# Attention loop of a macaron block unrolled over its eight passes, with each engine's order rotated across the pass boundary

## The chip, the cores and the metric

The kernel runs on one core of a Trainium2 chip. The metric is the device time of one execution in microseconds; a kernel is judged by the median of its runs. The engines are named as the profile names them: PE is TensorE (matmuls), PEld its weight loads, DVE VectorE, ACT ScalarE, POOL GpSimd, and SP SyncE, whose queue issues all DMAs of this kernel.

## The reference

The input x has 4 sequences of 256 tokens with 512 channels. Half a feed-forward, an attention, and half a feed-forward are added to it in turn:

```python
x = x + 0.5 * ffn(layernorm(x))
x = x + attention(layernorm(x))
x = x + 0.5 * ffn(layernorm(x))
```

The feed-forward has ternary weights. The attention has 32 query heads in 8 groups; the four heads of a group share one key head and one value head. What matters here, per head:

```python
q, k, v = rope(h @ Wq.T), rope(h @ Wk.T), h @ Wv.T
dt = softplus(h @ Win.T + dt_bias); G = cumsum(-dt * exp(A_log), within a chunk of 128)
y = causal_decayed(q, k, G) @ (v * dt)      # decay exp(G_i - G_j), also across chunks
y = y / sqrt(mean(y * y) + eps) * gnorm_w
out = (y * silu(h @ Wg.T)) @ Wo.T           # summed over all heads
```

## The kernel before, in words

Everything is kept near float32: each operand of a large product is split into a high part in fp32r and a low part (the rest), and a product is three matmuls, high by high, high by low and low by high (three_pass, L1182 to L1188).

There are three blocks: first_half (first feed-forward, the second norm, the v projection, the dt and G statistics), attention (L897 to L1261), and second_ffn. Between blocks all engines meet.

attention is a loop of 8 passes, one for each group of heads. On every engine it is a hardware loop (Fori), and the body is a hand-written list of steps in ORDER (L852 to L865). A letter is a kind of step and the number its index within the pass:

- W0 to W3: the split of the weights of k, q, g and o. ACT writes the high part (L1053), POOL the low part (L1010), for q DVE does (L1123). The raw weights come by DMA (L887); q and o share the buffer raw_qo.
- R0 to R9: k in two halves of 512 tokens (R0, R1), then q for the four heads in two halves. PE makes the product; ACT swaps the halves of the rotation into rot_sin (L1062, L1063); POOL multiplies by sin (R, L1018); DVE multiplies by cos (C, L1128) and adds both (A, L1133); ACT takes the high part (K, L1071), DVE the low part (L, L1137). Two PSUM banks: R(n) on PE waits for C(n-2).
- S0 to S11: scores, three blocks of 128 by 128 for each of the 4 sequences, for four heads at a time. S0 waits for the low parts of k and of the first four q heads, that is for L5; S6 waits for L9.
- E and M: the decay. SP loads rows of G broadcast to all partitions (g_rows, L977), POOL adds the causal mask (M, L1031), ACT takes the exponential (E, L1088); its bias comes from head_stats, which H0 on DVE copies from stats once in each pass (L1120). P on DVE multiplies score, decay and dt (L1146).
- Y0 to Y7: prob times v on PE (L1244), sums of squares on ACT (L1100), the root on POOL (L1034, L1036), and the scaled, gated result on DVE (L1161), one PSUM bank.
- G0 to G7: the gate product (PE), tanh (ACT, L1094), the gated product (DVE, L1154). T0 to T7: transposes of the result (PE, L1251), high part (ACT, L1107), low part (DVE, L1167). O0 to O7: output product (PE), added to x on DVE (X, L1175). G and O share two banks.

PE runs, in every pass, 10 R, 8 G, 8 O, 12 S, 8 Y and 8 T. Every engine works its own list strictly in order and waits for semaphores; Signal.now and Signal.last make the values from the loop register. The lists of all engines begin and end with the pass, so R0 of a pass comes after O7 of the pass before:

```python
"tensor": "R0 R1 R2 R3 G0 R4 R5 G1 R6 R7 S0 S1 ... Y7 T5 O4 T6 O5 T7 O6 O7"
"vector": "H0 W1 C0 C1 A0 A1 L0 C2 L1 C3 A2 A3 L2 L3 C4 C5 A4 A5 L4 L5 ... T7 X6 X7"
"gpsimd": "W0 W2 R0 R1 R2 R3 M0 M1 M2 R4 R5 W3 R6 R7 Y0 ... Y7"
```

SP issues in a pass: the o weights (after q's low part is made), v, four loads of g_rows (each when its buffer of two is free), then the next pass's weights of k, q and g.

Of the kernel before, what the change touches and what calls it, by code (L numbers as in the profile page):

```python
# [847 lines left out]
def steps(text):  # L848
    return [(s[0], int(s[1:])) for s in text.split()]
# [17 lines left out]
SHARED = [p for p in ORDER["tensor"] if p[0] in "GO"]  # L867
# [29 lines left out]
def attention(nc, place, x, ident, x_hi, x_lo, stats, ins, v_dram, g_dram, v_stored, q, ternary, q_loaded):  # L897

    with ExitStack() as ctx:
        sb = place.between(((XN + 6 * KB, GATE), (AHEAD, AX_HI), (AX_HI + 16 * KB, AX_LO), (AX_LO + 16 * KB, ARENA)))  # L900
# [64 lines left out]

        @block.sync
        def _(sp):
            def this_pass(g):
                sp.wait_ge(q_lo_done.sem, q_lo_done.now(g, 1))
                ins.load(sp, raw_qo, ins.w_o, g, ld_qo)  # L970
                sp.wait_ge(y_ready.sem, y_ready.last(g, NT))
                sp.dma_start(v[:, :, :], v_dram[ds(g, 1), :, :, :].rearrange("a p k n -> (a p) k n")
                             ).then_inc(ld_v.sem, 16)
                for b in range(B):
                    sp.wait_ge(decay_done.sem, decay_done.now(g, 3 * (b - 1)) if b >= 2 else
                               decay_done.last(g, 3 * (B + b - 1)))
                    sp.dma_start(g_rows[:, b % 2, :, :],  # L977
                                 g_dram[ds(g * REP, REP), b * L:(b + 1) * L].partition_broadcast(P)
                                 ).then_inc(ld_rows[b % 2].sem, 16)
# [16 lines left out]

        @block.gpsimd
        def _(pool):
            for sg in (lo_done, sin_done, mask_done, eps_done, rinv_done):
# [5 lines left out]
            with pool.Fori(0, KVH) as g:  # L1005

                def split_lo(n):
                    name = "kqgo"[n]
# [4 lines left out]
                for what, n in ORDER["gpsimd"]:  # L1013
                    if what == "W":
                        split_lo(n)
                    elif what == "R":
                        pool.wait_ge(swap_done.sem, swap_done.now(g, n + 1))
                        pool.tensor_tensor(rot_b[:, n % 2, :], rot_b[:, n % 2, :], sin,  # L1018
                                           ALU.mult).then_inc(sin_done.sem, 1)
                    elif what == "M":  # L1020
                        b, chunk = n // 2, n % 2
                        rows = g_rows[:, b % 2, :, chunk * P:(chunk + 1) * P]
                        causal = mask.rearrange("p (h i) -> p h i", h=REP)
                        pool.wait_ge(ld_rows[b % 2].sem, ld_rows[b % 2].now(g, 16 * (b // 2 + 1)))
                        if chunk:

                            pool.wait_ge(decay_done.sem, decay_done.now(g, 3 * b) if b else decay_done.last(g, 3 * B))
                            masked = g_masked[:, :, :]
                        else:
                            masked = rows  # L1030
                        pool.tensor_tensor(masked, rows, causal, ALU.add).then_inc(mask_done.sem, 1)  # L1031
                    elif what == "Y":
                        pool.wait_ge(square_done.sem, square_done.now(g, n + 1))
                        pool.tensor_tensor(sum_eps[:, n, :], sumsq[:, n, :], eps4[:, :], ALU.add).then_inc(eps_done.sem, 1)  # L1034
                        pool.wait_ge(eps_done.sem, eps_done.now(g, n + 1))
                        pool.tensor_tensor(rinv[:, n, :], sum_eps[:, n, :], power[:, :], ALU.pow).then_inc(rinv_done.sem, 1)  # L1036

        @block.scalar
        def _(act):
            for sg in (hi_done, swap_done, qk_hi_done, tanh_done, decay_done, square_done, zhi_done):  # L1040
                sg.start(act)
# [1 line left out]
            with act.Fori(0, KVH) as g:

                def split_hi(n):
# [2 lines left out]
                    act.wait_ge(loaded.sem, loaded.now(g, count))

                    user, k = ((rot_ready, 2), (rot_ready, NR), (mul_ready, mul_at("G", NT - 1) + 1),  # L1050
                               (mul_ready, len(SHARED)))[n]
                    act.wait_ge(user.sem, user.last(g, k))
                    act.activation(w[name][0][:, :, :], raw[name][:, :, :], ACT.Copy).then_inc(hi_done.sem, 1)  # L1053

                for what, n in ORDER["scalar"]:
                    if what == "W":
                        split_hi(n)
                    elif what == "R":

                        act.wait_ge(rot_ready.sem, rot_ready.now(g, n + 1))  # L1060
                        act.wait_ge(rot_done.sem, used(rot_done, g, n, 2))
                        act.activation(rot_b[0:64, n % 2, :], rot_bank[n % 2][64:128, :], ACT.Copy)  # L1062
                        act.activation(rot_b[64:128, n % 2, :], rot_bank[n % 2][0:64, :],  # L1063
                                       ACT.Copy).then_inc(swap_done.sem, 1)
                    elif what == "K":
                        act.wait_ge(rot_done.sem, rot_done.now(g, n + 1))
                        if n == 0:
                            act.wait_ge(score_ready.sem, score_ready.last(g, 3 * B))
                        elif n == 2 + REP + 1:
                            act.wait_ge(score_ready.sem, score_ready.now(g, 3 * B // 2))  # L1070
                        act.activation(rotated(0, n), rot_a[:, n % 2, :], ACT.Copy).then_inc(qk_hi_done.sem, 1)  # L1071
# [261 lines left out]
```

## Time and profile before

| what | us |
|---|---|
| median of 3 runs | 1128.96 |
| the runs | 1127.09 to 1128.99 |
| span of the profiled execution, first to last instruction | 1123.6 |
| its own time | not listed; the runs are 3.5 to 5.4 above the span |
| attention loop on PE, R0 of pass 0 to the norm after it | 204.35 to 998.53 |

The span is what the trace covers. The views used are the page's busy times, the waits of one engine, tables of busy time by stage, and the timeline of one engine. In the timeline a matmul is longer than the distance to the next, since matmuls overlap: the distance between two starts is what counts.

### The profile page before, as it was taken

Reading aid. Unit: us, or ns where it says so; the run is one execution under the profiler, and the core shown is the slowest. Engines: PE = TensorE matmul, PEld = TensorE weight load, DVE = VectorE, ACT = ScalarE, POOL = GpSimd, SP = SyncE. Lnnn points to the kernel's source line nnn. Section 1 sums busy time; section 2 is a strip of 40 time slices with the busy share of each in tenths; the row PEclk is TensorE's granted clock in tenths of the full one; section 3 lists DMA queues with packets and bytes.
Section 4 is the critical chain, followed back from the end, with each engine's and each line's share of the span. In section 5 each row is a group of like instructions: output and inputs, shape, how many; then the busy total and the mean of one; then the engine's idle time right before and its main releaser. Section 6 shows DMA issues by size and latency. Waiting matters only on the chain. (4 is left out here: it accounts for less than half of the span.)

```text
span 1123.6 us, 17583 instructions
## 1 busy us (share of the span) xinstructions
PE 1063.9 (95%) x5234; PEld 803.5 (72%) x5234; DVE 716.3 (64%) x1339; ACT 555.3 (49%) x1465; POOL 458.4 (41%) x404
## 2 busy tenths in 40 slices
PE   4999999899999999998999999899999989989998
PEld 3444478678778877886887788688778878864443
DVE  6965521486687578768766876876686588653211
ACT  5534123575467457636745764574466457423310
POOL 1434100563464266337526633742564275214320
PEclk9999999999999999999999999999999999989999
DMA  9121043312023021202402120230202024000001
GB/s 378 82 103 62 0 150 95 117 38 86 0 93 121 0 93 28 93 0 93 121 0 93 25 96 0 93 121 0 93 19 103 0 93 150 42 1 0 1 19 57
DMA packets 36598, 77.55 MB, mean 69 GB/s; under 512 B 2112, under 2 KB 27200, under 8 KB 32480
## 3 DMA queue, kind: packets, MB, share of 16 engines
q1 hardware_dynamic: 36576, 77.28, 19.9%
q8 instruction: 11, 0.18, 0.1%
q14 instruction: 11, 0.09, 0.0%
HBM read 66.52 MB, written 10.75 MB: 69 GB/s over the span
## 5 line engine op out<-in xcount | busy, mean ns | idle before, releaser
L1018 POOL TENSOR_TENSOR rot_sin<-rot_sin,rotary_and_mask 128x512 f32<-128x512 f32 x80 | 118.8, 1497 | 87.9 <-ACT rot_sin L1063 87.8
L1146 DVE SCALAR_TENSOR_TENSOR prob<-s,head_stats,prob 128x128 f32<-128x128 f32 x384 | 105.2, 344 | 32.6 <-PE s L1186 32.5
L1133 DVE TENSOR_TENSOR rot_cos<-rot_cos,rot_sin 128x512 f32<-128x512 f32 x80 | 117.6, 1509 | 0.0
L1186 PE MATMUL r<-ax_hi,wq_hi 128*128 128x512 f32 x256 | 101.3, 396 | 11.2 <-DVE rot_cos L1128 11.2
L1034 POOL TENSOR_TENSOR sum_eps<-sumsq,eps 128x4 f32<-128x4 f32 x64 | 16.4, 257 | 230.8 <-ACT squares L1100 230.8
L1100 ACT ACTIVATE squares<-y 128x128 f16<-128x128 f32 x256 | 67.2, 276 | 74.6 <-PE y L1244 74.4
L1186 PE MATMUL j<-wo_hi,z_t_hi 128*128 128x512 f32 x256 | 103.7, 405 | 0.0
L1186 PE MATMUL j<-wg_hi,ax_hi 128*128 128x512 f32 x256 | 103.3, 403 | 0.0
L1186 PE MATMUL j<-wg_lo,ax_hi 128*128 128x512 f32 x256 | 101.1, 395 | 0.0
L1186 PE MATMUL j<-wg_hi,ax_lo 128*128 128x512 f32 x256 | 100.9, 394 | 0.0
L1186 PE MATMUL j<-wo_hi,z_t_lo 128*128 128x512 f32 x256 | 100.2, 391 | 0.0
L1186 PE MATMUL r<-ax_hi,wq_lo 128*128 128x512 f32 x256 | 99.8, 390 | 0.0
L1186 PE MATMUL j<-wo_lo,z_t_hi 128*128 128x512 f32 x256 | 99.7, 389 | 0.0
L1186 PE MATMUL r<-ax_lo,wq_hi 128*128 128x512 f32 x256 | 99.7, 389 | 0.0
L1244 PEld LDWEIGHTS y<-v,prob 128*128 128x128 f32 x768 | 95.5, 191 | 5.2
L1244 PE MATMUL y<-v,prob 128*128 128x128 f32 x768 | 95.9, 274 | 0.0
L1167 DVE SCALAR_TENSOR_TENSOR z_t_lo<-zt,gnorm,z_t_hi 128x512 fp32r<-128x512 f32 x64 | 47.9, 749 | 68.8 <-ACT z_t_hi L1107 68.8
L419 POOL TENSOR_TENSOR inner_lo_ffn<-prod_ffn,inner_hi_ffn 128x512 f32 (+1 forms) x44 | 52.0, 1183 | 90.1 <-ACT inner_hi_ffn L351 90.1
L1161 DVE SCALAR_TENSOR_TENSOR z<-y,rinv,z 128x128 f32<-128x128 f32 x256 | 72.0, 344 | 21.5 <-POOL rinv L1036 20.1
L1088 ACT ACTIVATE prob<-g_rows,head_stats 128x128 f32<-128x128 f32 x256 | 81.0, 400 | 0.2
L1062 ACT ACTIVATE rot_sin<-r 64x512 f32<-64x512 f32 x80 | 47.6, 595 | 64.7 <-PE r L1186 63.5
L375 DVE TENSOR_TENSOR prod_ffn<-u_ffn,gate_ffn 128x512 f32<-128x512 f32 x44 | 30.4, 691 | 74.5 <-PE u_ffn L303 61.1
(156 smaller groups left out, 2554.1 us busy)
## 6 DMA issues: line engine op xcount, KB each, us to landing
g_rows<-g_rows_dram SPq DMA_DIRECT2D x32, 512.0 KB, 6.8
raw_qo<-in_w_q SPq DMA_DIRECT2D x8, 1024.0 KB, 8.2
raw_g<-in_w_g SPq DMA_DIRECT2D x8, 1024.0 KB, 10.3
raw_qo<-in_w_o SPq DMA_DIRECT2D x8, 1024.0 KB, 4.9
ternary<-q SPq DMA_DIRECT2D x3, 1408.0 KB, 5.7
q<-ternary SPq DMA_DIRECT2D x3, 1408.0 KB, 8.8
v_by_head<-v_tiles SPq DMA_DIRECT2D x16, 256.0 KB, 2.3
v<-v_by_head SPq DMA_DIRECT2D x8, 512.0 KB, 5.6
```

Of the source, the lines that this page charges most:

```text
L375: dve.tensor_tensor(self.prod[:, slot, :], self.up_bank[slot][:, :], self.gate[:, slot, :], ALU.mult).then_inc(self.prod_ready.sem, 1)
L419: pool.tensor_tensor(self.inner_lo[part].rearrange("p a n -> p (a n)"), self.prod[:, slot, :], self.inner_hi[part].rearrange("p a n -> p ( ...
L1018: pool.tensor_tensor(rot_b[:, n % 2, :], rot_b[:, n % 2, :], sin, ALU.mult).then_inc(sin_done.sem, 1)
L1062: act.activation(rot_b[0:64, n % 2, :], rot_bank[n % 2][64:128, :], ACT.Copy)
L1088: last = act.activation(prob[:, b % 2, m, h, :], rows, ACT.Exp, bias=bias)
L1100: last = act.activation(junk[:, h, :], y_bank[:, h * D:(h + 1) * D], ACT.Square, scale=(4.0 / D) ** 0.5, accum_out=sumsq[:, n, h:h + 1])
L1133: dve.tensor_tensor(rot_a[:, n % 2, :], rot_a[:, n % 2, :], rot_b[:, n % 2, :], ALU.add).then_inc(rot_done.sem, 1)
L1146: last = dve.scalar_tensor_tensor(out=p, in0=s_bank[n % 2][:, h * P:(h + 1) * P], scalar=head[:, 2 * b + kc, h:h + 1], in1=p, op0=ALU.mult ...
L1161: last = dve.scalar_tensor_tensor(out=zt, in0=y_bank[:, h * D:(h + 1) * D], scalar=rinv[:, n, h:h + 1], in1=zt, op0=ALU.mult, op1=ALU.mult)
L1167: dve.scalar_tensor_tensor(out=z_lo[:, n % 2, :, :].rearrange("p h i -> p (h i)"), in0=z_bank[:, :], scalar=gnorm[:, 0:1], in1=z_hi[:, n % ...
L1186: last = pe.matmul(out, a(k)[i], b(k)[j], start=k == k_range[0] and n == 0, stop=k == k_range[-1] and n == 2)
L1244: last = pe.matmul(y_bank[:, h * D:(h + 1) * D], prob[:, b % 2, m, h, :], v[:, 2 * b + kc, :], start=m == mine[0][0], stop=m == mine[-1][0])
```

## The change

All loops over the eight passes become straight-line code. passes(engine) runs through turns -1 to 7; a step with a plus belongs to the next pass (turn + 1), so that turn -1 holds only the plus steps of pass 0, and turn 7 has none. Semaphore values are constants (until); a wait that would be for zero or less is left out, and so are the credits that the engines gave at the start. The copy H0 goes: E and P read their scalars from stats. PE's list now begins at R7; R0 to R6, G0 and G1 of the next pass stand among and behind this pass's O products. SP's loads have a list as well. The work itself is the same.

```diff
 ORDER = {
     "tensor": steps(
-        "R0 R1 R2 R3 G0 R4 R5 G1 R6 R7 S0 S1 G2 Y0 S2 S3 G3 S4 S5 Y1 T0 R8 R9 Y2 T1 G4 G5 Y3 S6 S7 T2 O0 S8 "
-        "Y4 S9 O1 S10 T3 S11 Y5 G6 G7 Y6 T4 O2 O3 Y7 T5 O4 T6 O5 T7 O6 O7"),
+        "R7 S0 S1 G2 Y0 S2 S3 R8 S4 Y1 G3 R9 S5 T0 Y2 G4 T1 G5 Y3 S6 S7 O0 S8 Y4 O1 S9 T2 S10 Y5 G6 G7 T3 S11 Y6 O2 "
+        "T4 O3 T5 R0+ R1+ Y7 R2+ O4 T6 O5 T7 R3+ O6 O7 G0+ R4+ R5+ R6+ G1+"),
     "scalar": steps(
-        "W0 W1 W2 R0 R1 K0 R2 R3 K1 W3 G0 K2 K3 R4 R5 E0 E1 K4 K5 G1 R6 R7 E2 E3 Y0 E4 G2 G3 K6 K7 E5 Y1 E6 "
-        "T0 R8 R9 Y2 E7 G4 K8 K9 G5 T1 Y3 E8 E9 T2 Y4 E10 E11 Y5 T3 G6 G7 Y6 T4 Y7 T5 T6 T7"),
+        "K1 R3 W3 K2 G0 R4 K3 R5 E1 R6 K4 K5 R7 G1 E2 Y0 E3 G2 K6 E4 E5 Y1 R8 G3 K7 T0 R9 Y2 K8 G4 T1 E6 K9 Y3 E7 "
+        "G5 E8 W0+ Y4 W1+ E9 E10 Y5 T2 E11 G6 G7 T3 Y6 T4 W2+ R0+ T5 R1+ E0+ Y7 T6 K0+ R2+ T7"),
     "vector": steps(
-        "H0 W1 C0 C1 A0 A1 L0 C2 L1 C3 A2 A3 L2 L3 C4 C5 A4 A5 L4 L5 G0 G1 C6 P0 P1 C7 A6 A7 P2 P3 Y0 P4 L6 "
-        "L7 G2 G3 Y1 T0 C8 P5 C9 A8 A9 Y2 L8 L9 G4 T1 P6 P7 Y3 G5 P8 P9 T2 Y4 X0 X1 T3 Y5 G6 G7 P10 P11 Y6 T4 "
-        "X2 X3 T5 Y7 T6 X4 X5 T7 X6 X7"),
+        "L2 A3 C4 L3 A4 C5 A5 G0 L4 L5 P0 P1 C6 C7 A6 P2 Y0 G1 L6 A7 P3 P4 G2 G3 Y1 C8 L7 T0 A8 C9 P5 Y2 A9 L8 L9 "
+        "G4 P6 T1 Y3 G5 P7 P8 Y4 X0 P9 X1 P10 T2 Y5 G6 P11 T3 G7 Y6 T4 X2 W1+ X3 C0+ T5 C1+ Y7 T6 X4 A0+ X5 A1+ T7 "
+        "X6 L0+ C2+ L1+ A2+ C3+ X7"),
     "gpsimd": steps(
-        "W0 W2 R0 R1 R2 R3 M0 M1 M2 R4 R5 W3 R6 R7 Y0 M3 M4 M5 Y1 R8 R9 Y2 M6 Y3 Y4 M7 Y5 Y6 Y7"),
+        "R2 R3 R4 R5 R6 M2 W3 Y0 M3 R7 M4 Y1 R8 M5 Y2 R9 Y3 Y4 M6 M7 Y5 M0+ Y6 W0+ W2+ R0+ R1+ Y7 M1+"),
+    "sync": steps("R0 R1 K0+ O0 G0+ V0 R2 Q0+ R3"),
 }
...
+def passes(engine):
+
+    for turn in range(-1, KVH):
+        for what, n, ahead in ORDER[engine]:
+            if 0 <= turn + ahead < KVH and (ahead or turn >= 0):
+                yield what, n, turn + ahead
...
+        def until(eng, sg, g, k):
+
+            if g * sg.per + k > 0:
+                eng.wait_ge(sg.sem, g * sg.per + k)
...
+        def dt(g, chunk, h):
+            return stats[:, chunk, g * REP + h:g * REP + h + 1]
...
-            with sp.Fori(0, KVH - 1) as g:
-                this_pass(g)
...
+            for what, n, g in passes("sync"):
+                if what == "K" and g:
+                    until(sp, lo_done, g - 1, 1)
+                    ins.load(sp, raw_k, ins.w_k, g, ld_k)
+                elif what == "G" and g:
+                    until(sp, lo_done, g - 1, 2)
+                    ins.load(sp, raw_g, ins.w_g, g, ld_g)
+                elif what == "Q" and g:
+                    until(sp, lo_done, g - 1, 3)
+                    ins.load(sp, raw_qo, ins.w_q, g, ld_qo)
+                elif what == "O":
+                    until(sp, q_lo_done, g, 1)
+                    ins.load(sp, raw_qo, ins.w_o, g, ld_qo)
+                elif what == "V":
+                    until(sp, y_ready, g, 0)
+                    sp.dma_start(v[:, :, :], v_dram[g, :, :, :]).then_inc(ld_v.sem, 16)
+                elif what == "R":
+                    until(sp, decay_done, g, 3 * (n - 1))
+                    sp.dma_start(g_rows[:, n % 2, :, :],
+                                 g_dram[g * REP:(g + 1) * REP, n * L:(n + 1) * L].partition_broadcast(P)
+                                 ).then_inc(ld_rows[n % 2].sem, 16)
...
-                    if what == "H":
-                        dve.wait_ge(decay_done.sem, decay_done.last(g, 3 * B))
-                        dve.wait_ge(prob_done.sem, prob_done.last(g, 3 * B))
-                        dve.tensor_copy(head[:, :, :], stats[:, :, ds(g * REP, REP)]).then_inc(head_copied.sem, 1)
...
```

## Rows read from the trace of the kernel before

**Rows 1.** The page, busy time of TensorE, share of the span, instructions.

```profile
PE 1063.9 (95%) x5234; PEld 803.5 (72%) x5234; DVE 716.3 (64%) x1339; ACT 555.3 (49%) x1465; POOL 458.4 (41%) x404
```

**Rows 2.** Waits of PE over the span: us in total, times, longest us.

```profile
PE s L1186 <- DVE q_lo L1137: 16.4, 8, 2.1
...
PE r L1186 <- DVE rot_cos L1128: 11.2, 7, 1.6
PE r L1186 <- POOL wk_lo L1010: 4.4, 1, 4.4
```

**Rows 3.** Timeline of PE in pass 3: start, us, instruction, idle before and releaser.

```profile
500.21 0.39 PE L1186 MATMUL j<-wo_hi,z_t_lo 128*128 128x512 f32 x1
500.44 0.39 PE L1186 MATMUL r<-ax_hi,wk_hi 128*128 128x512 f32 x1
...
505.65 0.39 PE L1186 MATMUL r<-ax_hi,wk_lo 128*128 128x512 f32 x1
507.64 0.50 PE L1186 MATMUL r<-ax_hi,wq_hi 128*128 128x512 f32 x1 [1.60 <-DVE rot_cos L1128]
...
529.32 0.39 PE L1186 MATMUL r<-ax_hi,wq_lo 128*128 128x512 f32 x1
531.76 0.49 PE L1186 MATMUL s<-q_hi,k_hi 128*128 128x512 f32 x1 [2.05 <-DVE q_lo L1137]
```

**Rows 4.** Busy time by pass: stretch, length, busy per engine, granted clock, DMA, GB/s.

```profile
204.30:301.70 97.40, 95.30 (x477) 80.38 (x478) 67.53 (x134) 58.78 (x164) 46.43 (x38) 0.98 0.19 63
301.70:401.10 99.40, 95.76 (x478) 80.34 (x477) 71.82 (x136) 56.58 (x162) 47.85 (x38) 0.98 0.18 61
...
500.40:598.20 97.80, 94.15 (x478) 79.20 (x478) 71.92 (x136) 56.60 (x162) 47.93 (x38) 1.00 0.21 62
```

**Rows 5.** Timeline of DVE in pass 3.

```profile
501.44 3.34 DVE L1120 COPY head_stats<-stats 128x80 f32 x1
504.70 2.28 DVE L1123 TENSOR_TENSOR wq_lo<-raw_qo,wq_hi 128x2048 fp32r<-128x2048 f32 x1
...
519.88 2.38 DVE L1137 TENSOR_TENSOR q_lo<-rot_cos,q_hi 128x512 fp32r<-128x512 f32 x2
...
523.70 6.54 DVE L1133 TENSOR_TENSOR rot_cos<-rot_cos,rot_sin 128x512 f32<-128x512 f32 x2
530.16 1.46 DVE L1137 TENSOR_TENSOR q_lo<-rot_cos,q_hi 128x512 fp32r<-128x512 f32 x2
```

**Rows 6.** Timeline of POOL in pass 3.

```profile
500.12 4.61 POOL L1010 TENSOR_TENSOR wg_lo<-raw_g,wg_hi 128x2048 fp32r<-128x2048 f32 x1 [2.31 <-ACT wg_hi L1053]
...
519.36 1.74 POOL L1031 TENSOR_TENSOR g_rows<-g_rows,rotary_and_mask 128x512 f32<-128x512 f32 x1
...
524.63 5.06 POOL L1010 TENSOR_TENSOR wo_lo<-raw_qo,wo_hi 128x2048 fp32r<-128x2048 f32 x1
```

**Rows 7.** Straight-line matmuls of the v projection: busy us, mean ns.

```profile
L742 PE MATMUL g_ffn<-wv_hi,ax_lo 128*128 128x512 f32 x64 | 24.9, 389 | 0.0
```

**Rows 8.** ACT and DVE by line, 305 to 990 us: busy us, mean ns, idle before.

```profile
L1062 ACT ACTIVATE rot_sin<-r 64x512 f32<-64x512 f32 x70 | 41.6, 595 | 58.5 <-PE r L1186 57.5
L1071 ACT ACTIVATE q_hi<-rot_cos 128x512 fp32r<-128x512 f32 x56 | 34.4, 627 | 43.6 <-DVE rot_cos L1133 41.9 <-PE s L1186 1.7
...
L1128 DVE TENSOR_TENSOR rot_cos<-r,rotary_and_mask 128x512 f32<-128x512 f32 x70 | 47.5, 686 | 13.2 <-ACT rot_sin L1063 12.4
```

**Rows 9.** The tile g_rows: POOL's additions, ns min/median/max, and the landing of its loads.

```profile
L1031 POOL TENSOR_TENSOR g_rows<-g_rows,rotary_and_mask x32: 1282/1518/1751, 219.5 to 950.7; 128x512 f32<-128x512 f32 x32
...
DMA to landing us min/median/max: 4.8/6.8/8.8
```

**Rows 10.** Timeline of PE at the loop's start.

```profile
204.35 0.79 PE L1186 MATMUL r<-ax_hi,wk_hi 128*128 128x512 f32 x1 [4.37 <-POOL wk_lo L1010]
```

**Rows 11.** Timeline of SP's DMA queue: the last store of v ahead of the loop.

```profile
200.63 0.37 SPq L583 DMA_DIRECT2D v_by_head<-v_tiles  x1
```

**Rows 12.** The tile v_by_head: landing of its transfers.

```profile
DMA to landing us min/median/max: 2.3/3.0/9.3
```

More of the change, by code:

```diff
@@ L848, in steps @@
 def steps(text):
[L849 removed]
+    return [(s[0], int(s[1:].rstrip("+")), s.endswith("+")) for s in text.split()]
 ORDER = {
     "tensor": steps(
[L854 to L855 removed]
+        "R7 S0 S1 G2 Y0 S2 S3 R8 S4 Y1 G3 R9 S5 T0 Y2 G4 T1 G5 Y3 S6 S7 O0 S8 Y4 O1 S9 T2 S10 Y5 G6 G7 T3 S11 Y6 O2 "
+        "T4 O3 T5 R0+ R1+ Y7 R2+ O4 T6 O5 T7 R3+ O6 O7 G0+ R4+ R5+ R6+ G1+"),
     "scalar": steps(
[L857 to L858 removed]
+        "K1 R3 W3 K2 G0 R4 K3 R5 E1 R6 K4 K5 R7 G1 E2 Y0 E3 G2 K6 E4 E5 Y1 R8 G3 K7 T0 R9 Y2 K8 G4 T1 E6 K9 Y3 E7 "
+        "G5 E8 W0+ Y4 W1+ E9 E10 Y5 T2 E11 G6 G7 T3 Y6 T4 W2+ R0+ T5 R1+ E0+ Y7 T6 K0+ R2+ T7"),
     "vector": steps(
[3 rows of a table removed]
+        "L2 A3 C4 L3 A4 C5 A5 G0 L4 L5 P0 P1 C6 C7 A6 P2 Y0 G1 L6 A7 P3 P4 G2 G3 Y1 C8 L7 T0 A8 C9 P5 Y2 A9 L8 L9 "
+        "G4 P6 T1 Y3 G5 P7 P8 Y4 X0 P9 X1 P10 T2 Y5 G6 P11 T3 G7 Y6 T4 X2 W1+ X3 C0+ T5 C1+ Y7 T6 X4 A0+ X5 A1+ T7 "
+        "X6 L0+ C2+ L1+ A2+ C3+ X7"),
     "gpsimd": steps(
[L864 removed]
+        "R2 R3 R4 R5 R6 M2 W3 Y0 M3 R7 M4 Y1 R8 M5 Y2 R9 Y3 Y4 M6 M7 Y5 M0+ Y6 W0+ W2+ R0+ R1+ Y7 M1+"),
+    "sync": steps("R0 R1 K0+ O0 G0+ V0 R2 Q0+ R3"),
 }
 NR = 2 + 2 * REP
[L867 removed]
 BLOCKS = ((0, 0), (0, 1), (1, 1))
+def passes(engine):
[3 more added lines that the diff above has]
+                yield what, n, turn + ahead
+SHARED = [p for p in passes("tensor") if p[0] in "GO"]
 class AttentionInputs:
@@ L947, in attention @@
         z_done, zt_ready, zhi_done, zlo_done = (sig(n, NT) for n in ("z_done", "zt_ready", "zhi_done", "zlo_done"))
-        head_copied = sig("head_copied", 1)
-        def used(sg, g, n, ring):
-            return sg.now(g, n - ring + 1) if n >= ring else sg.last(g, sg.per + n - ring + 1)
+        def until(eng, sg, g, k):
+            if g * sg.per + k > 0:
+                eng.wait_ge(sg.sem, g * sg.per + k)
         def rotated(part, n):
@@ L959, in rotated, with mul_at @@
             return (q_hi, q_lo)[part][:, 1 - s + h, :]
-        def mul_at(what, t):
-            return SHARED.index((what, t))
+        def mul_at(what, g, n):
+            return SHARED.index((what, n, g))
+        def dt(g, chunk, h):
+            return stats[:, chunk, g * REP + h:g * REP + h + 1]
         block = ctx.enter_context(nc.Block())
@@ L967, in _ @@
         def _(sp):
[L968 to L979, printed above, removed]
@@ L994, in _ @@
+            until(sp, lo_done, KVH, 0)
+            until(sp, rot_ready, KVH, 0)
             for m in range(3):
@@ L998, in _ @@
         def _(pool):
-            for sg in (lo_done, sin_done, mask_done, eps_done, rinv_done):
-                sg.start(pool)
             pool.memset(eps4[:, :], 4 * EPS).then_inc(consts_ready, 1)
@@ L1004, in _ @@
             pool.wait_ge(table_loaded, 32)
-            with pool.Fori(0, KVH) as g:
-                def split_lo(n):
+            for what, n, g in passes("gpsimd"):
+                if what == "W":
                     name = "kqgo"[n]
-                    pool.wait_ge(hi_done.sem, hi_done.now(g, n + 1))
+                    until(pool, hi_done, g, n + 1)
                     pool.tensor_tensor(w[name][1][:, :, :], raw[name][:, :, :], w[name][0][:, :, :].bitcast(F32),
                                        ALU.subtract).then_inc(lo_done.sem, 1)
[L1013 to L1036, printed above, removed]
@@ new lines, in _ @@
+                elif what == "R":
+                    until(pool, swap_done, g, n + 1)
+                    pool.tensor_tensor(rot_b[:, n % 2, :], rot_b[:, n % 2, :], sin, ALU.mult).then_inc(sin_done.sem, 1)
+                elif what == "M":
+                    b, chunk = n // 2, n % 2
+                    rows = g_rows[:, b % 2, :, chunk * P:(chunk + 1) * P]
+                    causal = mask.rearrange("p (h i) -> p h i", h=REP)
+                    until(pool, ld_rows[b % 2], g, 16 * (b // 2 + 1))
+                    if chunk:
+                        until(pool, decay_done, g, 3 * b)
+                        masked = g_masked[:, :, :]
+                    else:
+                        masked = rows
+                    pool.tensor_tensor(masked, rows, causal, ALU.add).then_inc(mask_done.sem, 1)
+                elif what == "Y":
+                    until(pool, square_done, g, n + 1)
+                    pool.tensor_tensor(sum_eps[:, n, :], sumsq[:, n, :], eps4[:, :], ALU.add).then_inc(eps_done.sem, 1)
+                    until(pool, eps_done, g, n + 1)
+                    pool.tensor_tensor(rinv[:, n, :], sum_eps[:, n, :], power[:, :], ALU.pow).then_inc(rinv_done.sem, 1)
@@ L1038, in _ @@
         @block.scalar
         def _(act):
[L1040 to L1041 removed]
             act.wait_ge(table_loaded, 32)
[L1043 to L1045 removed]
+            for what, n, g in passes("scalar"):
+                if what == "W":
                     name = "kqgo"[n]
                     loaded, count = ((ld_k, 16), (ld_qo, 16), (ld_g, 16), (ld_qo, 32))[n]
[L1048 to L1052, printed above, removed]
[L1053 to L1108 removed]
@@ L1177, in _ @@
         @block.tensor
         def _(pe):
-            for sg in (rot_ready, mul_ready, score_ready, y_ready, zt_ready):
-                sg.start(pe)
             def three_pass(out, a, b, k_range):
@@ new lines, in mul_free @@
+            def mul_free(m):
+                if m >= 2:
+                    what, t, g = SHARED[m - 2]
+                    until(pe, silu_done if what == "G" else x_added, g, t + 1)
+            for what, n, g in passes("tensor"):
+                if what == "R":
+                    if n == 0:
+                        until(pe, lo_done, g, 1)
+                    elif n == 2:
+                        until(pe, q_lo_done, g, 1)
+                    until(pe, cos_done, g, n - 1)
+                    s, h = (n, 0) if n < 2 else ((n - 2) // REP, (n - 2) % REP)
+                    wt, cols = w["k" if n < 2 else "q"], slice(s * HALF, (s + 1) * HALF)
+                    three_pass(rot_bank[n % 2][:, :], lambda k: [m[:, k, h * D:(h + 1) * D] for m in wt],
+                               lambda k: (x_hi[:, k, cols], x_lo[:, k, cols]), range(KT)).then_inc(rot_ready.sem, 1)
+                elif what == "G":
+                    if n == 0:
+                        until(pe, lo_done, g, 2)
+                    m = mul_at("G", g, n)
+                    mul_free(m)
+                    rows = slice(n * P, (n + 1) * P)
+                    three_pass(mul_bank[m % 2][:, :], lambda k: (x_hi[:, k, rows], x_lo[:, k, rows]),
+                               lambda k: [a[:, k, :] for a in w["g"]], range(KT)).then_inc(mul_ready.sem, 1)
+                elif what == "S":
+                    b, (kc, qc) = n // 3, BLOCKS[n % 3]
+                    until(pe, qk_lo_done, g, 2 + REP * (b // 2 + 1))
+                    until(pe, prob_done, g, n - 1)
+                    keys = slice((2 * b + kc) * P, (2 * b + kc + 1) * P)
+                    heads = slice(1 - b // 2, 1 - b // 2 + REP)
+                    queries = slice((2 * (b % 2) + qc) * P, (2 * (b % 2) + qc + 1) * P)
+                    three_pass(s_bank[n % 2][:, :], lambda k: (k_hi[:, keys], k_lo[:, keys]),
+                               lambda k: (q_hi[:, heads, queries], q_lo[:, heads, queries]),
+                               range(1)).then_inc(score_ready.sem, 1)
+                elif what == "Y":
+                    b, qc = n // 2, n % 2
+                    if n == 0:
+                        until(pe, ld_v, g, 16)
+                    until(pe, prob_done, g, 3 * b + (3 if qc else 1))
+                    until(pe, z_done, g, n)
+                    mine = [(m, kc) for m, (kc, c) in enumerate(BLOCKS) if c == qc]
+                    for h in range(REP):
+                        for m, kc in mine:
+                            last = pe.matmul(y_bank[:, h * D:(h + 1) * D], prob[:, b % 2, m, h, :],
+                                             v[:, 2 * b + kc, :], start=m == mine[0][0], stop=m == mine[-1][0])
+                    last.then_inc(y_ready.sem, 1)
+                elif what == "T":
+                    until(pe, z_done, g, n + 1)
+                    until(pe, zlo_done, g, n)
+                    for h in range(REP):
+                        last = pe.transpose(z_bank[:, h * P:(h + 1) * P], z[:, n % 4, h, :], ident[:, :])
+                    last.then_inc(zt_ready.sem, 1)
+                elif what == "O":
+                    if n == 0:
+                        until(pe, lo_done, g, 3)
+                    m = mul_at("O", g, n)
+                    mul_free(m)
+                    until(pe, zhi_done, g, n + 1)
+                    until(pe, zlo_done, g, n + 1)
+                    three_pass(mul_bank[m % 2][:, :], lambda h: (z_hi[:, n % 2, h, :], z_lo[:, n % 2, h, :]),
+                               lambda h: [a[:, h, :] for a in w["o"]], range(REP)).then_inc(mul_ready.sem, 1)
```

287 lines of the change are left out of this document (113 added, 174 removed).

## The prediction, made blind

> **What bounds the kernel now.** I read the page first. PE has a matmul running for 95% of the span, so the time is PE's own work plus the places where it stands still [rows 1]. The second view is what PE waits for. Of the waits in the attention loop three count: 16.4 us in 8 waits at the scores for q_lo, 11.2 us in 7 waits at a rotation product for rot_cos, and 4.4 us once for wk_lo [rows 2]. Busy time hides part of such a gap, as a matmul is shown 0.39 us long while the next starts 0.23 us after it. So I measure gaps from start to start in the timeline: R1's last matmul to R2's first takes 1.99 us instead of 0.23, a stall of 1.76; R7's last to S0's first takes 2.44, a stall of 2.21 [rows 3].
>
> The third view is the table by pass. Pass 3 takes 97.8 us at a granted clock of 1.00, and so does one other. Passes 1, 2, 4, 5 and 6 take 99.3 to 99.4 at a mean clock of 0.98 (one row stands for the five): for a short stretch behind the stall at S0 the clock is at its lower level, 1.2 instead of 2.4 GHz, and that costs 1.5 to 1.6 us [rows 4]. Without any stall a pass at full clock is 97.8 - 1.76 - 2.21 = 93.8 us.
>
> Why are R2 and S0 late? At the pass's start DVE copies head_stats, which takes 3.34 us and ends with POOL's wg_lo (500.12 plus 4.61); only then comes wq_lo, 2.28 us, and behind it C0, for which R2 waits [rows 5, 6]. Later POOL runs wo_lo, 524.63 to 529.69, and the two additions that DVE began at 523.70 take 6.54 us in place of some 1.3. The low parts L4 and L5 follow at 530.16, and S0 waits for L5 [rows 5, 6]. Both stalls are thus DVE held up while POOL makes a large low part.
>
> **The change, part by part.**
>
> Unrolling. PE goes from O7 to the next R0 in 0.23 us, the distance of any two matmuls [rows 3], and the unrolled v projection shows the same 389 ns matmuls as the loop [rows 7]. So the back edge costs nothing, straight-line code costs nothing, and I put both at 0. The Trainium skill (Runtime: NRT & Kernel Launch, Instruction fetch mechanics) has a taken branch to a far target wait for a fetch before execution goes on; by that rule the seven back edges would each give something back beside my sum, and the trace disagrees for PE.
>
> Head copy gone, C0 moved. H0 no longer stands ahead of W1. W1+ follows X2, C0+ follows X3, and on PE Y7 stands between R1+ and R2+. R2's stall goes: 7 x 1.76 = 12.3 us. What is late next? ACT's W2+ lets POOL's wg_lo (4.6 us) start about when wq_lo does. If POOL is first, wq_lo ends some 5 us later, and C0 is 0.7 us late for R2+ by my layout; if DVE is first, nothing is late. Bound 0 to 0.7 us a pass.
>
> R0 to R6 and G0, G1 moved behind the O products. Two PE steps stand where a chain must fit in one: R4, R5, R6 follow each other, and R6 waits for C4. From R4's end the swap takes 2 x 0.60, C 0.69, with about 0.3 for handing on: 2.2 us against R5's 12 x 0.227 = 2.72 [rows 8]. It fits. (R0, R1, R2 in pass 0 is the same pattern, and only 7 passes wait there [rows 2].)
>
> wo_lo moved from between R5 and R6 to behind R6 and M2. Counted from R5's end, S0 is due after R6, G1 and R7, at 8.16. ACT swaps R6 from 2.9 to 4.1; K4 and K5 (0.63 each) end at 4.8 and 5.4 [rows 8]. POOL multiplies R6, a tile of M's shape, until about 5.4. L4 is waiting by then and comes next, M2 (about 1.3) follows until 7.2, L5 ends near 7.8, and then comes wo_lo. That alternation is seen before: M on POOL from 519.36 takes 1.74 us instead of 1.28, and two low parts on DVE beside it take 2.38 [rows 5, 6]. So S0's stall of 8 x 2.21 = 17.7 us goes, with 0.3 to spare. Behind it A6 waits for the end of wo_lo, which P2, Y0 and S4 can bear.
>
> Clock. The lower level followed a stall of 2.2 us in five passes and not in three. With both stalls gone I take all of it back: (99.36 - 97.8) x 5 = 7.8 us. Bounds: 0 (other waits bring it down again) to 7.8.
>
> New waits. I laid PE's list out at 2.72 us for R, G and O, 0.69 for S, 0.9 or 1.8 for Y and 0.4 for T, and followed ACT, POOL and DVE through theirs. K7 now holds ACT until S5 is done, and behind it stand T0, R9's swap and Y2; S6, due 9.0 us after S5, gets L9 some 8.6 us after it. Y2 and Y4 on PE have 0.5 to 1 us. I take 0.5 us a pass, 4 us; bounds 0 to 16 (two places at 1 us).
>
> The loads. SP's Q+, G+ and K+ are issued half a pass or more ahead of their splits; rows R0+ are issued after E8 and wanted 10 us later, with landings of 4.8 to 8.8 us [rows 9]. Price 0; cover gone would show as a late M0+ or M4.
>
> The start. This speaks against the change. POOL's list in turn -1 is M0, W0, W2: the first low part of k stands behind the mask, and M0 needs g_rows. PE starts R0 at 204.35 now, released by wk_lo [rows 10]. The last v store is issued at 201.0 and lands 2.3 us later at the least [rows 11, 12], so SP issues g_rows at about 203.3. Landing 4.8 to 8.8; with little else in flight I take 5.2: 208.5. M0 1.3 (1.28 the least), wk_lo about 1.3 more, hand over 0.1: R0 at 211.3, 7.0 us late; bounds 6.6 to 10.7 [rows 9]. The lower clock at the restart may last longer than now: 0.5, bounds -0.2 to 1.5.
>
> The tail, pass 7 without plus steps, is O4 to O7 as before: 0.
>
> Sum: 12.3 + 17.7 + 7.8 - 4 - 7.0 - 0.5 = 26.3 us. The span of 1123.6 becomes 1097.3. The median shown is 5.4 above that span, and I keep the distance: 1102.7.
>
> **The rivals.**
>
> Nothing new waits. The same sum without the 4 us: 1098.7. For it: every chain in my layout has some reserve. Against: reserves of 0.3 to 0.6 us, laid out by hand. Chance 0.2.
>
> Gain partly given back. S0, S6 or R2+ keep waits of about 1 us at two places a pass, 16 us in place of 4: 1114.7; with the lower clock again in five passes 1122.5. For it: the port alternation between DVE and POOL stretches single additions by 0.5 to 1.1 us [rows 5]. Against: most P, Y and T work on DVE reads PSUM and is not seen stretched. Chance 0.15.
>
> wo_lo ahead of L5, slower than before. Place: DVE behind R6. It decides when L4 is not waiting yet as POOL ends R6's multiplication: then M2 goes first, L4 after it, wo_lo takes its 5.06 us, and L5 ends near 12.9 where S0 is due at 8.16. That is 4.8 us in each of 8 passes, 38 us, and the lower clock in all, 8 x 1.56 = 12.5, against 30.3 us of gain: 1149. For it: exactly this order costs S0 its 2.2 us today. Against: both hang on R6's swap, K4 is 0.63 us behind it and POOL's multiplication 1.28, so L4 has 0.6 us in hand. The Trainium skill (SBUF — State Buffer, Who interferes with whom) makes the port that both engines share an exclusive lock, held for a whole instruction by whoever starts first, when DVE reads two SBUF inputs; by that rule the trace agrees, 6.54 us for two additions beside wo_lo [rows 5]. Chance 0.07.
>
> The forecast keeps 0.58.
>
> **How the numbers follow.** The predicted time is the forecast's, 1102.7 us. About 0.2%, 2.3 us, is what a measurement can tell from no change. The range: the low end is the case of no new waits with the cheapest start and some rounding (1098.7 - 0.6, less what runs differ by, 1.9, and a further 1 us of clock), 1095. The high end takes in the dearer start (3.7 and 1.0 more: 1107.4) and the first part of the second rival, 1118; its upper part and the slower case, near 0.13, stay out. Faster by over 0.2% holds the forecast, the first rival and nearly all of the second: 0.91. Within 0.2%: 0.02. Slower: 0.07, the third rival.
>
> **What would show it.** PE's waits for rot_cos and q_lo are gone or under 1 us each; passes take 94 to 94.5 us at clock 1.00; DVE has no 6 us pair of additions ahead of S0, and A6 is what stands beside wo_lo; L5 ends less than 1 us before S0. At the start R0 waits for wk_lo until about 211, with g_rows landing ahead. The prediction is wrong if S0 waits 4 us or more, if the clock still reads 0.98 in most passes, if R0 starts before 208, or if ACT, rather than DVE or POOL, ends a recurring wait of PE.

## The result, and the profile after

The changed kernel takes 1091.85 us (median of 4 runs, 1091.38 to 1095.78) against 1128.97: a ratio of 0.968, 95% interval 0.966 to 0.970. That is 37.1 us gained. 26.3 were forecast, and the time lies below the low end of the range, 1095. The profiled execution took 1091.38 us with a span of 1089.5, so 1.9 us lie around the span. Between the two profiled executions the span fell by 34.1 us; the 37.1 compare medians.

What PE waits for, over the span (us in total, times, longest us):

```profile
PE t_ffn L151 <- DVE xn_ffn L142: 13.1, 2, 8.9
PE r L1177 <- POOL wk_lo L1020: 10.6, 1, 10.6
PE t_ffn L151 <- DVE xn_attn L142: 2.8, 1, 2.8
```

The two recurring waits of [rows 2] are gone and none has come in their place; wk_lo once waits longer, 10.6 us in place of 4.4. The table by pass, from one R0 to the next (three of the six such stretches behind the first; columns as in [rows 4]):

```profile
291.80:385.30 93.50, 93.50 (x478) 79.14 (x477) 62.52 (x136) 56.44 (x162) 45.86 (x38) 1.00 0.22 65
385.30:478.90 93.60, 93.60 (x480) 79.22 (x478) 62.60 (x136) 56.44 (x162) 45.96 (x38) 1.00 0.22 66
478.90:572.40 93.50, 93.50 (x478) 79.13 (x476) 62.52 (x136) 56.45 (x162) 45.86 (x38) 1.00 0.22 65
```

All six read 93.5 or 93.6 us at clock 1.00 (93.54 from start to start), where [rows 4] had 97.8 at best and 99.4 mostly. PE is busy for all of it. Only the first stretch, behind the wait at the loop's start, reads 0.98. DVE is shown busy 62.5 us instead of 71.9, though all that left it is the copy, shown as 3.34 us and really 0.2 (experiment below): the other 9 us or so of a pass were waiting inside its instructions. Now the stretch ahead of S0, DVE first, then POOL, then PE:

```profile
514.51 0.69 DVE L1127 TENSOR_TENSOR rot_cos<-rot_cos,rot_sin 128x512 f32<-128x512 f32 x1 [0.69 <-POOL rot_sin L1024]
515.12 0.68 DVE L1147 SCALAR_TENSOR_TENSOR z<-z,j 128x512 f32<-128x512 f32 x1
516.51 2.93 DVE L1131 TENSOR_TENSOR q_lo<-rot_cos,q_hi 128x512 fp32r<-128x512 f32 x2 [0.71 <-ACT q_hi L1072]
520.74 2.16 DVE L1139 SCALAR_TENSOR_TENSOR prob<-s,stats,prob 128x128 f32<-128x128 f32 x8 [1.30 <-PE s L1177]
522.82 1.28 DVE L1123 TENSOR_TENSOR rot_cos<-r,rotary_and_mask 128x512 f32<-128x512 f32 x2
524.02 0.68 DVE L1127 TENSOR_TENSOR rot_cos<-rot_cos,rot_sin 128x512 f32<-128x512 f32 x1
```

```profile
515.90 1.29 POOL L1024 TENSOR_TENSOR rot_sin<-rot_sin,rotary_and_mask 128x512 f32<-128x512 f32 x1 [1.42 <-ACT rot_sin L1064]
517.15 1.74 POOL L1036 TENSOR_TENSOR g_rows<-g_rows,rotary_and_mask 128x512 f32<-128x512 f32 x1
518.85 5.06 POOL L1020 TENSOR_TENSOR wo_lo<-raw_qo,wo_hi 128x2048 fp32r<-128x2048 f32 x1
```

```profile
519.63 0.39 PE L1177 MATMUL r<-ax_hi,wq_lo 128*128 128x512 f32 x1
519.86 0.39 PE L1177 MATMUL s<-q_hi,k_hi 128*128 128x512 f32 x1
```

This is the order that was forecast up to S0. A5 at 514.51 takes 0.69 us, where the pair with A5 took 6.54 in [rows 5]. L4 and L5 together take 2.93, which fits L4 waiting for POOL's R6 and L5 for M2. L5 ends at 519.44, ahead of S0 at 519.86. wo_lo is shown 5.06 us from 518.85, and L5 is still running in its first 0.6. Beside wo_lo DVE then makes products that read one operand from PSUM (s, r), and they are not stretched: 2.16 us for eight, 0.64 each for two. A6, which was to wait for wo_lo, begins at 524.02, just behind its end at 523.91, and takes 0.68.

The start, on PE and on POOL:

```profile
210.38 0.79 PE L1177 MATMUL r<-ax_hi,wk_hi 128*128 128x512 f32 x1 [10.65 <-POOL wk_lo L1020]
```

```profile
207.85 1.26 POOL L1036 TENSOR_TENSOR g_rows<-g_rows,rotary_and_mask 128x512 f32<-128x512 f32 x1 [6.45 <-DMA g_rows<-g_rows_dram]
209.07 1.26 POOL L1020 TENSOR_TENSOR wk_lo<-raw_k,wk_hi 128x512 fp32r<-128x512 f32 x1
```

R0 starts 6.0 us later than in [rows 10], because the mask addition waits for its load, issued at 202.76, and wk_lo stands behind it.

### The profile page after: what moved, and what is told of

It is laid out like the page before. It is cut to its first block and busy times, and to the rows that moved or that the text cites. A ratio compares the mean times of both kernels' runs of the same rounds, so it can differ in the third digit from the quotient of the medians.

```text
span 1089.5 us, 16258 instructions
## 1 busy us (share of the span) xinstructions
PE 1051.6 (97%) x5234; PEld 797.7 (73%) x5234; DVE 648.1 (59%) x1331; ACT 554.3 (51%) x1465; POOL 444.3 (41%) x404
## 5 line engine op out<-in xcount | busy, mean ns | idle before, releaser
L1024 POOL TENSOR_TENSOR rot_sin<-rot_sin,rotary_and_mask 128x512 f32<-128x512 f32 x80 | 103.6, 1297 | 150.0 <-ACT rot_sin L1064 150.0
L1139 DVE SCALAR_TENSOR_TENSOR prob<-s,stats,prob 128x128 f32<-128x128 f32 x384 | 105.6, 341 | 51.4 <-PE s L1177 43.6
L1039 POOL TENSOR_TENSOR sum_eps<-sumsq,eps 128x4 f32<-128x4 f32 x64 | 13.0, 203 | 208.2 <-ACT squares L1100 208.2
L1123 DVE TENSOR_TENSOR rot_cos<-r,rotary_and_mask 128x512 f32<-128x512 f32 x80 | 54.2, 686 | 60.9 <-ACT rot_sin L1064 60.0
L1088 ACT ACTIVATE prob<-g_rows,stats 128x128 f32<-128x128 f32 x256 | 81.2, 399 | 9.5 <-POOL g_rows L1036 9.1
L1131 DVE TENSOR_TENSOR q_lo<-rot_cos,q_hi 128x512 fp32r<-128x512 f32 x64 | 66.5, 1049 | 21.3 <-ACT q_hi L1072 20.4
```

The costliest lines, as they stand in the source:

```text
L1088: last = act.activation(prob[:, b % 2, m, h, :], rows, ACT.Exp, bias=bias)
L1123: dve.tensor_tensor(rot_a[:, n % 2, :], rot_bank[n % 2][:, :], cos, ALU.mult).then_inc(cos_done.sem, 1)
L1131: dve.tensor_tensor(rotated(1, n), rot_a[:, n % 2, :], rotated(0, n).bitcast(F32), ALU.subtract).then_inc(qk_lo_done.sem, 1)
L1139: last = dve.scalar_tensor_tensor(out=p, in0=s_bank[n % 2][:, h * P:(h + 1) * P], scalar=dt(g, 2 * b + kc, h), in1=p, op0=ALU.mult, op1=AL ...
```

## The experiments

The account to test was theory A: VectorE is locked out while GpSimd makes a large low part, and both stalls and the lower clock come from that. Against it stood, in turn, the back edge, the copy by itself, the rotation as such, and a fixed time around the span.

### The kernel before, profiled again

No edit.

> The kernel before, profiled once more. Theory A (the number of passes with a stretch at the lower clock changes from run to run): the span differs from 1123.6 us by about 1.56 us for each pass more or less than five at the lower clock, and the run's time is the span plus the same 1.9 us that lies around the changed kernel's. Rival B (a fixed 5.4 us lies around the span of the kernel before, and less around the changed one): the span is 1123 to 1124 again, the time 5.4 above it.

Span 1127.6, time 1129.4: 1.8 us around the span. Two of the seven later passes, from R0 to R0 (the other five are at 99.3 or 99.4):

```profile
304.60:404.00 99.40, 95.76 (x478) 80.38 (x477) 71.83 (x136) 56.59 (x162) 47.85 (x38) 0.98 0.17 61
...
702.00:799.80 97.80, 94.16 (x478) 79.23 (x478) 71.91 (x136) 56.60 (x162) 47.94 (x38) 1.00 0.17 62
```

Six of the seven later passes are at 0.98, not five. The first profile was a short execution of the kernel before: 1123.6 + 1.9 = 1125.5 us, below all runs shown. So the fixed 5.4 us are refuted. But theory A's rule for the span, 1.56 us for each pass more at the lower clock, explains only 1.6 of the 4.0 us between the spans. R0 starts 2.8 us later here, at 207.12 against 204.35, and the clock shows where that comes from, in the first block (columns as in [rows 4]; this execution, then that of [rows 1]):

```profile
115.00:120.00 5.00, 4.09 (x12) 2.07 (x13) 3.23 (x6) 0.60 (x1) 1.00 (x3) 0.52 0.01 2
```

```profile
115.00:120.00 5.00, 3.93 (x20) 2.06 (x21) 3.20 (x6) 0.60 (x1) 1.16 (x3) 1.00 0.00 2
```

Just ahead of it PE waits 2.8 us for xn_attn, the second norm, in both, and the clock is at its lower level behind it in one of them only. That block is the same in the changed kernel.

### Unrolling alone, then the head copy gone as well

The eight passes are unrolled, all lists stay as before, and but for SP's loads of the next weights, as before, no step stands in the next pass's turn. The second kernel also drops the copy. Of the first edit, in part:

```diff
+            for what, n, g in passes("vector"):
+                if what == "H":
+                    until(dve, decay_done, g, 0)
+                    until(dve, prob_done, g, 0)
+                    dve.tensor_copy(head[:, :, :], stats[:, :, g * REP:(g + 1) * REP]).then_inc(head_copied.sem, 1)
...
+    "sync": steps("O0 V0 R0 R1 R2 R3 K0+ Q0+ G0+"),
```

> The eight passes unrolled, waits on constants, every list and the head copy as before. Theory A (unrolling by itself gives nothing, as the trace showed no gap at the back edge on TensorE): 1127 to 1130 us, still 7 stalls of 1.76 us and 8 of 2.21. Rival B (the taken branch or the registers cost time on some engine of the chain): faster by 2 us or more, with shorter stalls at R2 or S0.

1127.48 us, ratio 0.9985 (0.9967 to 1.0002): no difference clear of noise, though the interval leaves room for 3.7 us. The stalls are 1.78 and 2.14 us. Theory A. The trace does show two small gains: S0's stall is 0.07 us shorter in each pass, and R0 starts 4.1 us behind the last matmul of the v projection (199.33 to 203.44) where the loop has 4.8 (199.59 to 204.35).

```diff
-        "H0 W1 C0 C1 A0 A1 L0 ...
+        "W1 C0 C1 A0 A1 L0 ...
```

> As the one before, and without the head copy. Theory A (what holds R2 up is the lock that wg_lo on GpSimd has, and wq_lo would wait for its end with or without the copy): R2's stall stays within 0.3 us of 1.76, the time within 2 us of the kernel with the copy. Rival B (the 3.3 us of the copy are its own price): wq_lo starts 3 us earlier, R2's stall goes, 12 us faster.

1126.19 us, ratio 0.9982 (0.9968 to 0.9997), which is 1.3 us below the kernel with the copy, and R2 still waits, 1.67 us. DVE in this kernel, without the copy, and POOL beside it:

```profile
499.34 5.55 DVE L1118 TENSOR_TENSOR wq_lo<-raw_qo,wq_hi 128x2048 fp32r<-128x2048 f32 x1
504.81 1.27 DVE L1123 TENSOR_TENSOR rot_cos<-r,rotary_and_mask 128x512 f32<-128x512 f32 x2
```

```profile
498.13 4.61 POOL L1020 TENSOR_TENSOR wg_lo<-raw_g,wg_hi 128x2048 fp32r<-128x2048 f32 x1 [2.31 <-ACT wg_hi L1058]
```

wq_lo begins about where the copy began and takes 5.55 us instead of 2.28: it stands in for the copy in the wait for wg_lo, which ends at 502.74. Nearly all of the copy's 3.34 us in [rows 5] was not its own. So some 33 to 37 us of the change's gain are in its lists: unrolling and dropping the copy together give 0.03% to 0.33% of the time.

### wg_lo behind the first rotations, in the kernel before

```diff
-        "W0 W2 R0 R1 R2 R3 M0 M1 M2 R4 R5 W3 R6 R7 Y0 ...
+        "W0 R0 R1 W2 R2 R3 M0 M1 M2 R4 R5 W3 R6 R7 Y0 ...
```

> The kernel before (loop, old lists, head copy), with wg_lo on GpSimd moved from ahead of the rotations R0 and R1 to behind them. Theory A (the head copy's 3.3 us and the lateness of wq_lo are both waiting for wg_lo): from pass 1 on the copy takes 0.2 us, wq_lo ends before R1's swap, R2 does not wait; in its place G0 waits about 2 us for wg_lo, so that the time stays within 6 us of the kernel before. Rival B (the copy is slow by itself): it keeps 3 us or more, and R2 keeps its stall of 1.5 us or more.

1134.89 us beside 1130.43. The copy and wq_lo:

```profile
506.30 0.20 DVE L1120 COPY head_stats<-stats 128x80 f32 x1
506.43 2.29 DVE L1123 TENSOR_TENSOR wq_lo<-raw_qo,wq_hi 128x2048 fp32r<-128x2048 f32 x1
```

The copy takes 0.20 us, and R2 does not wait. But what PE waits for is now

```profile
PE j L1186 <- POOL wg_lo L1010: 18.1, 8, 2.3
PE s L1186 <- DVE q_lo L1137: 15.4, 8, 2.2
```

G0 waits 2.42 us in each pass (from start to start, less the usual 0.23), and A0 and A1 are locked out instead (6.15 us for the pair). Theory A in both halves: the cause of R2's stall is wg_lo's place. In the old frame this other place costs as much at G0; further ones were not tried. Each time here is of a single run.

### wo_lo moved, in both kernels

In the kernel before, the one step alone:

```diff
-        "... M0 M1 M2 R4 R5 W3 R6 R7 Y0 ...
+        "... M0 M1 M2 R4 R5 R6 R7 W3 Y0 ...
```

> The kernel before (loop, old lists, head copy), with one step moved: wo_lo on GpSimd from between R5 and R6 to behind R7. Theory A (S0's stall is A5 behind wo_lo, and the passes at the lower clock hang on that stall): no wait for q_lo at S0 above 0.5 us, 17 us from the stall and 5 to 11 from the clock, 1101 to 1108 us, R2's stall of 1.76 us unchanged. Rival B (the wait only moves, as Y0's root on GpSimd then stands behind wo_lo and S4 or Y1 on TensorE wait for it): less than 8 us faster, with a wait of 1 us or more at Y1, Y2 or S4. Rival C (R2's stall alone brings the clock down): 17 us faster or less, half or more of the passes at 0.98.

1110.22 us, ratio 0.984 (0.982 to 0.986): half of the change's gain for one word in the loop. It is 2 us above what I expected. S0 no longer waits and none of the seven later passes is at the lower clock, but they take 96.7 us (from start to start 96.75) where 97.8 - 2.21 = 95.6 was due. What PE does ten microseconds later:

```profile
532.95 0.39 PE L1186 MATMUL j<-wg_hi,ax_lo 128*128 128x512 f32 x1
533.69 0.50 PE L1186 MATMUL s<-q_hi,k_hi 128*128 128x512 f32 x1 [0.35 <-DVE prob L1146]
...
534.25 0.40 PE L1186 MATMUL s<-q_hi,k_lo 128*128 128x512 f32 x1
534.72 0.50 PE L1186 MATMUL s<-q_hi,k_hi 128*128 128x512 f32 x1
...
535.29 0.39 PE L1186 MATMUL s<-q_hi,k_lo 128*128 128x512 f32 x1
535.85 0.35 PE L1244 MATMUL y<-v,prob 128*128 128x128 f32 x1 [0.16 <-DVE z L1161]
```

From start to start the three gaps are 0.51, 0.24 and 0.33 us above the usual 0.23, with some 0.3 more right behind them: S4, S5 and Y1 wait, since A6 and A7 on DVE now stand beside wo_lo (4.92 us for the pair) and hold the products behind them up. Theory A for S0 and the clock, rival B for 1.4 us a pass. The first pass adds to the time too:

```profile
203.70:301.50 97.80, 97.16 (x476) 81.30 (x477) 66.67 (x134) 58.75 (x164) 46.90 (x38) 0.97 0.19 63
```

It reads 0.97, where the kernel before has 0.98 [rows 4]: the lower level at the loop's start lasts longer, and its first 48 rotation products take 13.8 us instead of 12.4.

In the changed kernel, wo_lo back by one and by two places:

```diff
-        "R2 R3 R4 R5 R6 M2 W3 Y0 ...
+        "R2 R3 R4 R5 R6 W3 M2 Y0 ...
```

> The changed kernel with wo_lo put one place ahead on GpSimd, before M2. Theory A (low parts with two SBUF operands on VectorE wait for a GpSimd instruction that began first, and L5 has only the gap ahead of the next GpSimd instruction): L4 comes ahead of wo_lo, L5 behind it, S0 waits 3.5 to 5 us in each pass, a pass takes 97 to 98.5 us, more where the clock falls; 25 to 45 us slower than the changed kernel. Rival B (the two engines share bandwidth and are stretched in proportion): L5 ends at most 1 us late, passes within 1 us of 93.5.

1122.35 us in its one run, 30.5 above the changed kernel. S0 waits 2.90 us in all 8 passes:

```profile
530.62 0.39 PE L1177 MATMUL r<-ax_hi,wq_lo 128*128 128x512 f32 x1
533.75 0.50 PE L1177 MATMUL s<-q_hi,k_hi 128*128 128x512 f32 x1 [2.74 <-DVE q_lo L1131]
```

DVE and POOL:

```profile
527.50 6.20 DVE L1131 TENSOR_TENSOR q_lo<-rot_cos,q_hi 128x512 fp32r<-128x512 f32 x2 [0.72 <-ACT q_hi L1072]
```

```profile
526.88 1.29 POOL L1024 TENSOR_TENSOR rot_sin<-rot_sin,rotary_and_mask 128x512 f32<-128x512 f32 x1 [1.43 <-ACT rot_sin L1064]
528.14 5.00 POOL L1020 TENSOR_TENSOR wo_lo<-raw_qo,wo_hi 128x2048 fp32r<-128x2048 f32 x1
```

L4 gets in behind R6, L5 only behind wo_lo: 6.20 us for the pair instead of 2.93. The stall is under the 3.5 expected, probably as M2's 1.3 us no longer stand ahead of wo_lo. The passes alternate:

```profile
393.30:489.90 96.60, 93.86 (x480) 79.12 (x478) 65.87 (x136) 56.40 (x162) 45.80 (x38) 1.00 0.21 64
489.90:588.10 98.20, 95.46 (x479) 80.22 (x477) 65.85 (x136) 56.41 (x162) 45.74 (x38) 0.98 0.20 62
```

From start to start they are 96.57 and 98.22 us: 8 x 3.03 for the stall (96.57 - 93.54) and 4 x 1.65 for the clock make 30.8, close to the difference of 30.5. Rival B, the two engines stretched in proportion, had L5 at most 1 us late; the pair takes 3.3 us longer.

```diff
-        "R2 R3 R4 R5 R6 M2 W3 Y0 ...
+        "R2 R3 R4 R5 W3 R6 M2 Y0 ...
```

> The changed kernel with wo_lo back between R5 and R6 on GpSimd, the place that it had before. Theory A (the place of wo_lo alone decides S0's stall): S0 waits 1.5 to 5 us in each pass (1.5 if A5 gets the port ahead of wo_lo, 3 to 5 if wo_lo is first), and the time is 15 to 50 us above the changed kernel's. Rival B (the rotation, not the place of wo_lo, took the stall away): S0 waits under 0.5 us.

1125.86 us in its one run; S0 waits 3.14 us in each pass, five of the seven later ones are at the lower clock, and A5 is the one locked out:

```profile
331.14 5.08 DVE L1127 TENSOR_TENSOR rot_cos<-rot_cos,rot_sin 128x512 f32<-128x512 f32 x1 [0.68 <-POOL rot_sin L1024]
```

One word of GpSimd's list takes back 34 of the 37 us. The rotation did not by itself shield S0: theory A.

### The head copy in the rotated order

The copy is put back, and E and P read head_stats again; in the list:

```diff
-        ... T4 X2 W1+ X3 C0+ T5 ...
+        ... T4 X2 H0+ W1+ X3 C0+ T5 ...
```

> The changed kernel with the head copy put back, between X2 and W1 of the next pass. Theory A (the copy costs only where it meets a long GpSimd instruction; wg_lo starts about 0.6 us after wq_lo here): the copy takes 0.2 us, wq_lo begins 0.3 us later, still ahead of wg_lo or in a tie with it, and passes keep 93.5 to 93.7 us. Rival B (0.3 us is enough to let wg_lo win the port): wq_lo ends 4.5 us later, C0 is late for R2, and TensorE waits 0.5 us or more there in each pass.

1090.5 us in its one run, and the six stretches from R0 to R0 take 93.54. The copy takes 0.19 us each time. Theory A.

### The start

```diff
+        order = steps("W0+ W2+ M0+ R0+ R1+ M1+") if engine == "gpsimd" and turn < 0 else ORDER[engine]
```

> The changed kernel with GpSimd's list of turn -1 as W0 W2 M0 R0 R1 M1, so that the low parts of k and g do not stand behind the mask; all other turns as in the change. Theory A (R0 is late at the start only for that mask, which waits for the load of g_rows): R0 starts at 203.5 to 204.6 us in place of 210.4, and 5.5 to 6.5 us are gained in all, as the stretch at the lower clock costs about 1.4 to 1.7 us either way. Rival B (g_rows then holds up the first exponentials and K0 behind them on ScalarE, and the gain is lost in the first turn): under 3 us gained, with a wait at R4 or G0.

1086.41 us, ratio to the kernel before 0.963 (0.960 to 0.965), which is 5.4 below the changed kernel and the fastest of all. PE:

```profile
201.50 0.39 PE L742 MATMUL g_ffn<-wv_lo,ax_hi 128*128 128x512 f32 x1
205.60 0.79 PE L1178 MATMUL r<-ax_hi,wk_hi 128*128 128x512 f32 x1 [3.71 <-POOL wk_lo L1021]
```

R0 starts 4.1 us behind the last matmul of the v projection, where the changed kernel has 11.0. R0 is at 205.6, not at 203.5 to 204.6 as expected: the v projection itself ends 2.2 us later in this execution, behind a stretch at the lower clock some 85 us earlier (0.66 from 115 to 120 us, where the changed kernel's profile has 1.00). The median's 5.4 us are just under the 5.5 to 6.5 expected. No wait is seen at R4 or G0. Theory A.

## Why the prediction missed

**What held, by its own steps.** R2's and S0's stalls are gone. The chain ahead of S0 runs as laid out: L5 was put 7.8 us behind R5's end and comes at 7.7. Unrolling was put at 0, and alone it gives nothing clear of noise. C0 and R6 are not late, and the loads are no issue. The late start behind M0 is there. A6 was to wait behind wo_lo and did not have to, which changed nothing on PE. So the mechanism was right, and the steps that failed are sizes: four terms of the sum were mis-sized, all to the same side.

**New waits, 4 us: 0 measured.** I took 0.5 us a pass although my layout had reserve everywhere. PE has no gap above the usual distances in any of the six stretches (bounds were 0 to 16). This was caution put into the likeliest value instead of into the range, and the first rival, with its 0.2, was the better forecast.

**The distance from span to median, 5.4 us kept: 2.3 measured** (1091.85 - 1089.5)**.** I took all 5.4 for time around the span. Only 1.8 or 1.9 are; the other 3.5 were what the profiled execution was faster than the median run, which is luck of that execution. The second profile is 4.0 us longer: 1.6 from one more pass at the lower clock and 2.8 ahead of the loop, with 0.4 less behind it. The change takes away the cause of the first part: none of its six stretches is at the lower clock. It does not touch the second. How the median run of the kernel before divides its 3.5 us is not on record, so how much of these 3.0 us is the change's doing, and how much the chance of which executions were compared, stays open.

**The stalls' own size.** A pass without stalls is 93.54 us, not 93.8. Behind each stall the next matmul is about 0.1 us late as well (the 0.50 us matmuls in [rows 3]); in 8 passes the difference makes 2 us.

**The start, 7.0 + 0.5: 6.0 + 0.2.** g_rows was issued at 202.8 and M0 started at 207.85, so it waited 5.1 us for the load, as taken; the issue was put at 203.3 and came 0.5 us earlier, much as R0 does in the kernel that is only unrolled (0.65). The stretch at the lower clock costs 0.2 us more than before (the first 48 rotation products take 12.53 us instead of 12.37).

Together: 4.0 + 3.0 + 1.9 + 1.0 + 0.3 = 10.2 of the 10.8 us that the prediction is off. Most of the rest is in the clock term: five passes at the lower clock cost 8.2 us from start to start, not 7.8. The range already allowed for no new waits and a cheaper start at its low end. What it had no room for are the distance and the stalls' own size, 4.9 us together.

**The rivals.** The slower case was a real danger, priced 4.8 us a pass; with wo_lo one place earlier a like order costs 2.90 and, in every second pass, the clock. It did not occur in the change, as L4 was waiting from 516.51 when POOL ended R6's multiplication at 517.19, 0.7 us in hand where 0.6 was put. The mixed case did not occur in the change, but it is what the small edit to the kernel before does.

The Trainium skill (SBUF — State Buffer, Who interferes with whom) has a VectorE instruction with two SBUF inputs contend with a GpSimd one that reads SBUF, has the shared port pair as an exclusive lock, and lets the order of issue decide who blocks. The runs agree: 5.55 us for a wq_lo of 2.28, 0.20 or 3.34 us for the same copy, 5.08 for an addition of 0.68. The Trainium skill (Runtime: NRT & Kernel Launch, Instruction fetch mechanics) has a taken branch to a page outside the fetched window stall for a fetch, by which unrolling alone would have gained something. The ratio of 0.9985 (0.9967 to 1.0002) does not show it, and PE goes from O7 to R0 in 0.23 us with the loop as without.

**Open.** Which stall brings the clock down: with S0 waiting 2.1 to 2.2 us it fell in five or six of the seven later passes, with 2.90 in every other pass, with 3.14 in five of seven, and with only R2's 1.76 and the small ones behind it in none. With wg_lo later, where G0 waits 2.4 and S0 1.7 to 2.3, it fell in five. So the length of the stall does not decide it alone, and no run was made to separate length from timing.

## What to carry to other kernels

An instruction of VectorE with two SBUF operands that takes 3 or 5 us where its twin takes 0.7 is waiting inside its busy time: look at what GpSimd runs beside it, and move the long GpSimd instruction to where VectorE reads one operand from PSUM, as P and C do beside wo_lo here, or has nothing urgent. Before rotating a whole schedule, try the one move: one word in the list gave half of it, and one word takes nearly all of it away. A profile is one execution: compare its time with the median run before a distance between the two is carried into a forecast, and ask in which stage the executions differ and whether the change touches it.
